# Loading the names and context of phase 3 from another engine's queue, in 32 pieces instead of 4 loads

## The diff under test

The four loads of 1 MB by ScalarE (names and context, each to the lower and the upper 64 partitions) become 32 loads of 128 KB by SP: in each of the 8 chunks two (names and context of this chunk, one half of the partitions) behind the ninth-slot spread `s == 9` and two (the other half) behind `s == 12`. Phase 3 waits for all 32. The five weight loads, in `load(sp)` before, now stand one each behind the spreads 7, 8, 10, 11 and 13 of chunk 0. In chunk 0 SP waits at spread 7 until the weights of phase 2 are turned and `nat` is free.

```diff
+            FETCH, CONTEXT = (7, 8, 10, 11, 13), (9, 12)
...
-                    if first and v == 4:
-                        do("fetch", 0, c, q)
...
                 @block.sync
                 def _(sp):
-                    load(sp)
+                    def fetch(k):
+                        to, src, done = fetches[k]
+                        sp.dma_start(to, src).then_inc(done, 16)
...
                             for e, at, n in pieces[s]:
                                 sp.dma_start(WB[at:at + n, s % SLOTS, :],
                                              wmem[q, e:e + 1, :].to_broadcast([n, CW])).then_inc(s_wb[s % SLOTS], 16)
+                            if isinstance(c, int) and c == 0 and s == SLOTS:
+                                K.wait_read(sp, len(items) - 1)
+                            if isinstance(c, int) and c == 0 and s in FETCH:
+                                fetch(FETCH.index(s))
+                            if s in CONTEXT:
+                                h, part = S * CONTEXT.index(s), bass.ds(c * CT * BPT, CT * BPT)
+                                sp.dma_start(names[h:h + S, part, :], itok.rearrange("b k s -> k b s")[:, part, :]).then_inc(s_names, 16)
+                                sp.dma_start(weights[h:h + S, part, :], ctx_in.rearrange("b k s -> k b s")[:, part, :]).then_inc(s_names, 16)
...
-                        elif stage == "fetch":
-                            K.wait_read(act, len(items) - 1)
-                            for h in (0, S):
-                                act.dma_start(names[h:h + S, :, :], itok.rearrange("b k s -> k b s")).then_inc(s_names, 16)
-                                act.dma_start(weights[h:h + S, :, :], ctx_in.rearrange("b k s -> k b s")).then_inc(s_names, 16)
...
-                    dve.wait_ge(s_names, 64)
+                    dve.wait_ge(s_names, 64 * CHUNKS)
...
-                                act.wait_ge(s_names, 64)
+                                act.wait_ge(s_names, 64 * CHUNKS)
...
-                                dve.wait_ge(s_names, 64)
+                                dve.wait_ge(s_names, 64 * CHUNKS)
...
-                def load_later(sp):
-
-                    sp.dma_start(pin_n[:, :, :], p_in.rearrange("e (h p) i -> p (e h) i", p=P)).then_inc(s_w1, 16)
-                    sp.dma_start(pout_n[:, :, :], p_out.rearrange("e i d -> i e d")).then_inc(s_w1, 16)
...
+                fetches = [(pin_n[:, :, :], p_in.rearrange("e (h p) i -> p (e h) i", p=P), s_w1),
+                           (pout_n[:, :, :], p_out.rearrange("e i d -> i e d"), s_w1),
+                           (q_n[0][:, :, :], w_gate.rearrange("(k p) i -> p k i", p=P), s_w1),
...
```

More of the change, by code:

```diff
@@ L774, in weigh, with glu_phase @@
                                   ALU.mult).then_inc(self.s_wtok, 1)
-        def glu_phase(st, items, rows, W1H, W1L, W2H, W2L, W3H, W3L, gates, load, names, weights):
+        def glu_phase(st, items, rows, W1H, W1L, W2H, W2L, W3H, W3L, gates, fetches, names, weights):
             NU, NS, SLOTS, HD, LAG = NU0, ER + RU, 7, 3, 3
@@ L1242, in kernel_program @@
                         items.append(([(0, D, w3n[:, u * P:u * P + n])], n, D, W3H[0:n, u, :], W3L[0:n, u, :]))
-                def load_later(sp):
-                    sp.dma_start(pin_n[:, :, :], p_in.rearrange("e (h p) i -> p (e h) i", p=P)).then_inc(s_w1, 16)
-                    sp.dma_start(pout_n[:, :, :], p_out.rearrange("e i d -> i e d")).then_inc(s_w1, 16)
[L1247 to L1250, removed]
+                fetches = [(pin_n[:, :, :], p_in.rearrange("e (h p) i -> p (e h) i", p=P), s_w1),
+                           (pout_n[:, :, :], p_out.rearrange("e i d -> i e d"), s_w1),
+                           (q_n[0][:, :, :], w_gate.rearrange("(k p) i -> p k i", p=P), s_w1),
+                           (q_n[1][:, :, :], w_up.rearrange("(k p) i -> p k i", p=P), s_w1),
+                           (q_n[2][:, :], w_down, s_w1)]
+                glu_phase(st2, items, rows, W1H, W1L, W2H, W2L, W3H, W3L, Router(st2, wgT), fetches, *later)
         def gated_phase(st, gates, items, PIH, PIL, POH, POL):
```

## The computation

```python
x = x + _L0_xattn_ref(_layernorm(x), ctx_512, Wq, Wk, Wv, Wo, bo)                       # phase 1
x = x + _L0_ffn_ref(_layernorm(x), Wg, routing_bias, W1, W2, W3, Ws1, Ws2, Ws3)         # phase 2
x = x + _L1_xattn_ref(_layernorm(x), ctx_512, itok_BxS2xS, proj_in, proj_out)           # phase 3
x = x + _L1_ffn_ref(_layernorm(x), w_gate, w_up, w_down)                                # phase 4

def _L1_xattn_ref(x, weights, ensembles, proj_in, proj_out):
    h = relu(einsum('edi,bsi->bsed', proj_in, x))
    o = einsum('eid,bsed->bsei', proj_out, h)
    onehot = one_hot(ensembles, E)                       # ensembles = itok, the "names"
    gate = einsum('bks,bkse->bse', weights, onehot)      # weights = ctx_512
    return einsum('bsei,bse->bsi', o, gate)
```

## Where the time went without the edit

| | |
|---|---|
| device time, median of 3 | 1179.22 us (1178.14 to 1179.56) |
| the profiled execution's own time | 1179.24 us |
| its span | 1177.5 us |
| PE busy, of the span | 1051.9 us (89%) |
| DVE busy | 855.9 us (73%) |
| POOL busy | 612.5 us (52%) |
| ACT busy | 584.2 us (50%) |
| DMA queue q1 (issued by SP) | 54214 packets, 46.25 MB |
| DMA queue q10 (issued by ACT) | 17712 packets, 5.05 MB |

### Its profile

One profiled execution on the slowest core, in us unless ns is written; L12 is line 12 of the kernel. 1 busy time (PEld: TensorE's weight loads), 2 busy tenths in 40 slices (PEclk: granted clock), 3 DMA queues, 4 the chain that ended last, 5 costly groups with the idle time before them and its releaser, 6 DMA issues. The chain is left out here.

```text
span 1177.5 us, 20761 instructions
## 1 busy us (share of the span) xinstructions
PE 1051.9 (89%) x6287; PEld 814.0 (69%) x6287; DVE 855.9 (73%) x1808; ACT 584.2 (50%) x1047; POOL 612.5 (52%) x547
## 2 busy tenths in 40 slices
PE   3899999999997649999999999999899999993776
PEld 3677777777776637878787787878678888870333
DVE  4576767667665627777776767778689999995996
ACT  2343344334242526555665556555465555551655
POOL 3540441342230225665656565655479989985541
PEclk8799999999999879999999999999999999996555
DMA  5520000000000592321212121221000000000000
GB/s 138 145 53 8 14 16 7 16 13 13 10 4 1 161 146 63 97 85 50 83 52 83 53 88 46 90 87 49 18 1 1 1 0 0 0 1 1 18 27 27
DMA packets 71972, 51.87 MB, mean 44 GB/s; under 512 B 37956, under 2 KB 56646, under 8 KB 71926
## 3 DMA queue, kind: packets, MB, share of 16 engines
q1 hardware_dynamic: 54214, 46.25, 13.1%
q10 hardware_dynamic: 17712, 5.05, 3.4%
HBM read 49.04 MB, written 2.24 MB: 44 GB/s over the span
## 5 line engine op out<-in xcount | busy, mean ns | idle before, releaser
L1021 POOL TENSOR_TENSOR act<-act,WB 128x512 f32<-128x512 f32 (+1 forms) x176 | 226.8, 1291 | 203.7 <-ACT act L978 203.6
L1055 DVE TENSOR_TENSOR HL<-bank,HH 128x512 fp32r<-128x512 f32 x192 | 132.6, 691 | 121.2 <-ACT HH L983 117.6
L983 ACT CAST HH<-bank 128x512 fp32r<-128x512 f32 x192 | 112.6, 587 | 114.4 <-DVE bank L1051 105.6
L636 POOL TENSOR_TENSOR QB<-QH,one 128x512 bf16<-128x512 f32 x64 | 64.9, 1040 | 190.1 <-ACT QH L594 189.9
L978 ACT ACTIVATE act<-bank 128x512 f32<-128x512 f32 x192 | 115.5, 602 | 73.1 <-PE bank L917 50.1
L1051 DVE TENSOR_TENSOR bank<-bank,act 128x512 f32<-128x512 f32 x192 | 132.7, 691 | 8.6 <-POOL act L1021 6.8
L1394 ACT ACTIVATE HH<-bank 128x512 fp32r<-128x512 f32 x128 | 76.8, 600 | 81.7 <-PE bank L1347 80.6
L915 PE MATMUL bank<-XH,W1H 128*128 128x512 f32 x192 | 79.1, 412 | 17.8 <-ACT act L978 15.6
L1208 POOL TENSOR_TENSOR masked<-same,chl 128x512 fp32r<-128x512 f32 x64 | 84.1, 1315 | 16.7 <-DVE same L1199 16.7
L1444 DVE SCALAR_TENSOR_TENSOR HL<-bank,HH 128x512 fp32r<-128x512 f32 x128 | 83.4, 680 | 2.8 <-ACT HH L1394 2.6
L1425 POOL TENSOR_TENSOR acc<-acc,part 128x512 f32<-128x512 f32 x56 | 78.7, 1406 | 7.4 <-DVE part L1452 7.4
(11 more groups left out here) (246 smaller groups left out, 2661.2 us busy)
## 6 DMA issues: line engine op xcount, KB each, us to landing
WB<-wmem SPq DMA_DIRECT2D x64, 256.0 KB, 3.2
WB<-wmem SPq DMA_DIRECT2D x32, 170.0 KB
X<-in_x SPq DMA_DIRECT2D x4, 512.0 KB, 10.4
st_t<-in_ctx SPq DMA_DIRECT2D x16, 128.0 KB, 2.7
st_v<-in_ctx SPq DMA_DIRECT2D x64, 32.0 KB, 2.2
nat<-in_L_ffn_W SPq DMA_DIRECT2D x4, 512.0 KB
nat<-in_itok_BxS2xS ACTq DMA_DIRECT2D x2, 1024.0 KB, 13.4
nat<-in_ctx ACTq DMA_DIRECT2D x2, 1024.0 KB, 16.8
```

Of the source, the lines that this page charges most:

```text
L983: act.copy(HH[0:m, v % HD, :], U2.bank(v)[0:m, :]).then_inc(s_hi, 1)
L1021: pool.tensor_tensor(act1[0:m, v % HD, :], act1[0:m, v % HD, :], WB[0:m, s % SLOTS, :], ALU.mult).then_inc(s_gated, 1)
L1055: dve.tensor_tensor(HL[0:m, v % HD, :], U2.bank(v)[0:m, :], raw(HH[0:m, v % HD, :]), ALU.subtract).then_inc(U2.free, 1)
```

## Forecast, written ahead of the run

The prediction took TensorE to bound phase 2's steady chunks, busy 52.50 of 52.90 us. Its sum: 1179.2 - 18.1 (stall and slow matmuls) + 0.3 (disturbance) = 1161.4 us, range 1158.8 to 1165.0.

## Timing with the edit

Run time went down by 1.5%.

| | us | ratio to before |
|---|---|---|
| before, median of 4 | 1179.39 (1178.14 to 1179.86) | |
| after, median of 4 | 1161.57 (1161.04 to 1163.59) | 0.9853, 95% interval 0.9837 to 0.9868 |
| after, its profiled execution | 1162.08, span 1160.4 | |

The kernel is faster by 17.8 us. Three parts of the page of the kernel after: busy time of all engines, the clock, the DMA queues.

What follows compares the result with a forecast made beforehand.

Steps and rivals of the forecast that it cites:

- one hole, in chunk 0: Phase 2, chunk 0: ScalarE's four 1 MB load issues make its next Silu 18.24 us late; TensorE stands for 15.60 us.
- 15.8 us of standing: TensorE in chunk 0: the matmul after 418.34 started 15.77 us later than the 0.229 us rhythm gives; this goes.
- 2.3 us of matmuls at the low clock: TensorE behind the stall: 11 matmuls took 4.85 us against 2.5 us, 2.3 us more; this goes too.
- 2.3 us of SP's queue per chunk: SP, each chunk: four pieces, an eighth of loads that kept the queue about 18.7 us, add about 2.3 us in 52.9.
- 0.3 us of disturbance: Allowance of 0.3 us added to the forecast time for disturbance, with the added work lying on SP.
- The prediction's rival: SP: each piece costs some 7 us, 28 us per chunk; spreads late 3 us in 8 chunks, 1185 us; slower: chance 0.02.
- the issues leave ScalarE's order: Chunk 0: the change takes the load issues out of ScalarE's order, so stall and slow matmuls go, about 18.1 us.
- Its slack for a spread: SP: a spread is needed 8 or more units after it is asked for, an estimated 17 us; a few us late goes unnoticed.

## Review

### Why the prediction was right, and what it did not see

**What bounded the kernel, and the size of the hole.** The prediction read the steady chunks of phase 2 as bound by TensorE and found one hole, in chunk 0, where ScalarE's four issues of 1 MB loads kept its next Silu back by 18.24 us. It counted 15.8 us of standing and 2.3 us of matmuls at the low clock, 18.1 us together. In the profiles the stretch from the first matmul of phase 2 to the last store of expert weights went from 379.02 to 360.80 us, 18.22 less, and 18.14 of it in chunk 0. This part of the forecast, the hole on the bounding engine and its size, held. The median fell from 1179.39 to 1161.57 us, against a forecast of 1161.4 us.

**The clock's share.** During the stall, with TensorE standing, the granted clock fell (0.50 of full speed from 426.97 to 433.59 us of the span), and 11 matmuls behind it started 0.43 us apart (about 0.44 with the first) and not 0.229; the kernel after has granted clock 1.00 from 415 to 450 us, and the 2.3 us are gone with the stall. 0.43 us for 512 columns is the 1.2 GHz level. The Trainium skill ("TensorE: Matmul & The Clock Gate", Part 1) says that the slow level is the default and that activity releases it, and gives 426.7 ns from start to start for 512 columns there; the trace agrees. The Trainium skill's 215.7 ns at the fast level (the same page, "Wait — 56ns, not 53.3ns?") is less than the 0.229 us that these fp32r matmuls show, and the measurement decides.

**The costs on SP.** The prediction counted 2.3 us of SP's queue per chunk, an eighth of the 18.7 us that the whole loads had held ScalarE, and 0.3 us of disturbance. The issues of a chunk's four pieces take 2.55 us in the fourth chunk (0.67, 0.63, 0.63 and 0.62). That this is near 2.3 is luck: a hold does not shrink with the load, as a whole 1 MB load issued into an empty queue took 0.60 to 0.67 us too. With the loads of names and context left out altogether the same stretch took 360.73 us in place of 360.80, one execution each, so the disturbance of 0.3 us didn't show. The prediction's rival, that each piece would hold SP as long as a whole load held ScalarE, gave 7 us where the pieces took about 0.65; the longest, in chunk 0 behind a 1 MB load of weights, took 2.65 us.

**The step that did not hold.** The prediction gave as the reason that the issues leave ScalarE's order. Leaving it was neither enough nor needed. With all four loads issued by SP at one place, the kernel took 1181.09 us, no better than before: the issues held SP for 24.4 us, GpSimd's multiply got the expert weights issued behind them 12.3 us after their issue began, where such a transfer usually lands after 3.2, and TensorE stood three times, for 8.08, 1.49 and 5.54 us. With the 32 pieces issued by ScalarE, the kernel took 1161.87 us. With the four whole loads on ScalarE, about 15 us apart, it took 1162.28 us. So the forecast came out because the change also split the loads and spread them over eight chunks, and the prediction gave that no part in the gain. Its slack for a spread (needed 8 or more units after it is asked for) was enough for the pieces and not for the burst: by the same slack the unsplit loads on SP were to take 1161 to 1163 us, some 19 us less than measured.

**The main cause.** What cost 18 us was a backlog in one queue. Of four 1 MB loads in 256-byte rows issued back to back, the first held its engine for 0.67 us and the others for 4.26, 7.08 and 6.59 us; the same four loads issued by the same engine about 15 us apart held it for 0.67, 0.60, 0.60 and 0.64 us, and that spacing alone gave back the whole 18 us (1162.28 against 1180.20 us). In the burst 5500 to 5700 rows of 256 bytes were still to move each time one of the three long issues ended, and the third and fourth issue took as long as the queue took to move one load (an estimate of 6.6 to 6.9 us from 152 to 158 GB/s). The change works because it puts little into the queue at a time: two pieces are 1024 rows. The Trainium skill ("DMA: Bandwidth & Descriptors", "Issuing engines are not separate DMA queues") says that the sequencer's time to initiate a DMA is usually small relative to the DMA itself: with an empty queue the trace agrees, 0.6 to 0.7 us against 10.9 to 12.4 us to the landing, and behind a backlog the measured 4 to 7 us decide.

**The weights.** Moving the five weight loads of phases 3 and 4 made no difference: with them back in their old place the kernel took 1161.87 us.

**What stays open.** Whether the number of short rows or the bytes under way make the hold was not tried, and neither were the 32 pieces issued all at once. Nor was the burst of whole loads on SP run with the 1 MB of other weights out of its way, so how much of those 24.4 us the weights made is not known. The half microseconds that the kernel after spends more before phase 2 and behind the start of phase 3 lie within the spread of executions and were not followed.

### What to carry to other kernels

Read the length of every DMA issue in the timeline of the issuing engine: where the second and later loads of a burst take microseconds and the first does not, the queue is backed up and the engine's own work stands behind it. Space the loads out by about their landing time, or cut them into pieces and spread these out, before moving them to another queue; a queue that feeds a pipeline is as sensitive to the burst as the compute engine was, because later small loads arrive late too. A burst can delay small transfers on another queue as well, as the last point below shows. And a hole on the bounding engine costs its idle time plus the matmuls at the low clock behind it, here 15.8 and 2.3 us.

### What the runs showed of the hardware that was not expected

- The hold of an issue depends on what the queue still has to do. On ScalarE's queue: 0.67, 4.26, 7.08, 6.59 us in a burst, 0.67, 0.60, 0.60, 0.64 us spaced. On SP's queue, with spreads and a 1 MB load of weights also in it: 0.65, 11.00, 5.75, 6.85 us, and 7.24 us for the spread behind them.
- A DMA behind a burst in the same queue is late beyond its issue: 12.3 us from the start of its issue, which itself took 7.24 us, to the multiply that waited for it; a spread otherwise lands 3.2 us after its issue.
- A burst on one queue also delays transfers on the other. In the kernel before, SP issued five DMAs of spreads between 435.67 and 439.94 us, each in about 0.3 us, and their queue moved its first packet at 442.2 us, when ScalarE's burst ran out. With the four loads spaced on ScalarE, the spread that SP issued at 414.60 us, 2.8 us behind the first of them, landed 7.9 us after its issue. GpSimd waited for neither: in both cases the slack took it in.
